# A fused RWKV-style attention and mixture-of-experts block: G's mixing product issued with K's and V's, and two moves in TensorE's order

## The chip, the cores and the metric

The kernel runs on one core of one Trainium2 chip. The metric is the device time of one execution in microseconds. The time before is 851.65 us, the median of three runs (851.43, 851.65 and 857.47).

## The reference, cut to what matters

There are 32 sequences of 256 tokens with 128 channels. Each token goes through an attention block with a recurrent state and then through a routed feed-forward block; each has a residual and a layer norm.

```
delta = shifted - h
x0 = tanh((h + delta * x_proj_mu) @ xl_w1.T) @ xl_w2.T + xl_b2
x1 = tanh(x0).reshape(B, T, 5, 32)
mus = einsum('btnr,hnr->btnh', x1, x_out_w) + x_bias      # r, w, k, v, g
r, k, v, g = (h + delta * mu) @ weight.T                  # one mu and one weight each
w = tanh((h + delta * w_mu) @ w_w1.T) @ w_w2.T + w_b ;  wd = exp(-exp(w))
o_t = r_t S + sum(r_t * bonus * k_t) v_t ;  S = S * wd_t + k_t v_t^T
x = layernorm(x + (groupnorm(o) * silu(g)) @ o_w.T)
x = layernorm(x + shared_expert(x) + sum over the top 2 of 16 experts)
```

What matters here is the product that makes `mus`: five products of 32 ranks by 128 channels, one each for R, W, K, V and G. G's is the last of them. Its result is multiplied with delta, h is added, and the sum goes through `g_w` into the gate of the attention's output.

## The kernel before, in words

The first part of the kernel (some 500 us of it) handles 16 units u of two sequences, 512 tokens each. A unit goes through four stages: a (mixing, and the projections R, W, K, V, G), b (the recurrence, done as levels of halves inside chunks of 32 tokens plus a scan over the chunks), c (group norm, output product, layer norm, router) and f (the shared expert). The second part, the routed experts, and the last part, the sum and the norm, are not touched.

Each engine has its order written out by hand: `body(at)` lists calls, and `pipeline` runs the list once per iteration i from -4 to 18, where `at(d, op)` does op for unit i + d. On TensorE stage f is at unit i, stage c at i + 1, stage b at i + 2 and i + 3, and stage a at i + 3 and i + 4. So in one iteration TensorE works on five units by turns. From i = 0 to i = 12 all stages have work; before that there is no shared expert yet, and after that there is no new unit to mix. In the first iterations `fill` issues matmuls whose result nobody reads. Engines wait for one another by semaphores: `done(eng, name, u)` waits until `name` was signalled for unit u, `before(eng, name, u)` until it was for the unit before.

The names along TensorE's order that the change and the prediction touch (lines of the kernel before):

- `f_up(u, c)` (L555): chunk c of the shared expert's first product, into the PSUM bank `O1`. Chunks 1 to 3 wait for ScalarE's `f_hid` (L855), which reads the chunk before.
- `b_o_near(u)` (L487): the output's part from the same chunk of 32 tokens, 16 small matmuls into banks 2 and 3 of `psB`.
- `b_k_tok(u)` (L463): two transposes of the keys K into bank 0 of `psB`. It waits for `r32`, the end of GpSimd's fifth step `b_step(u, 4)` (L979, L981, L992), which scales K and R in place. ScalarE copies the turned keys to `k_tok` (L791).
- `a_mix_k_v(u)` (L341): the mixing products of K and V, into the banks P0 and P1 of `psP`. Each has 32 rows of weights: K's lie on partitions 64 to 95, V's on 96 to 127, and G's on 0 to 31.
- `b_kv(u)` (L475): the outer products of keys and values, 16 small matmuls into bank 1 of `psB`; waits for `k_tok`.
- `c_place(u)` (L530, L531): two small products of the router.
- `a_k(u)` (L332): the key projection into P0. ScalarE copies it to K (L758) and signals `k_done`.
- `a_mix_g(u)` (L341, with `adapt1b`): G's mixing product, into P1, once VectorE has read V's from there.
- `a_v(u)` (L419): the value projection into P0; it waits for `k_done`, since K lies there until ScalarE has copied it.
- `b_o_far(u)` (L497): the output's part from the state. `a_g(u)` (L425): the gate's projection, waits for `mixed4`, VectorE's sum for G (L1087, then L1098). `c_attn(u)` (L509): the output product, waits for `o_gated` (L1158).
- `b_level(u, 1)` and `b_level(u, 0)` (L455): waits for GpSimd's `r2` among others; `b_level(u, 0)` writes banks 0 and 1 of `psB`.

Every mixing product is followed on VectorE by a multiplication in place (`a_mul`, L1087) and an addition (`a_add`, L1098). A float32 matmul is issued by this kernel as one instruction, and the trace shows two records for it.

## Time and profile before

| | |
|---|---|
| median of three runs | 851.65 us |
| the profiled execution, its own time | 853.61 us |
| span of the profiled execution | 851.7 us |
| TensorE, VectorE, ScalarE, GpSimd busy | 93%, 63%, 56%, 64% of the span |
| mean granted TensorE clock | 0.978 of full speed |

The span is the time from the first to the last instruction of the profiled execution; 1.9 us of its own time lie outside of it. Times inside the trace are in microseconds from the start of the span. A row of the timeline holds instructions of one kind that follow each other: start, time, engine, line, and in brackets the idle time before them with what ended it.

### The profile page before, as it was taken

Reading aid. Unit: us, or ns where it says so; the run is one execution under the profiler, and the core shown is the slowest. Engines: PE = TensorE matmul, PEld = TensorE weight load, DVE = VectorE, ACT = ScalarE, POOL = GpSimd, SP = SyncE. Lnnn points to the kernel's source line nnn. Section 1 sums busy time; section 2 is a strip of 40 time slices with the busy share of each in tenths; the row PEclk is TensorE's granted clock in tenths of the full one; section 3 lists DMA queues with packets and bytes.
Section 4 is the critical chain, followed back from the end, with each engine's and each line's share of the span. In section 5 each row is a group of like instructions: output and inputs, shape, how many; then the busy total and the mean of one; then the engine's idle time right before and its main releaser. Section 6 shows DMA issues by size and latency. Waiting matters only on the chain.

```text
span 851.7 us, 27336 instructions
## 1 busy us (share of the span) xinstructions
PE 788.4 (93%) x8664; PEld 588.4 (69%) x8665; DVE 532.6 (63%) x1714; ACT 480.7 (56%) x1249; POOL 545.4 (64%) x678
## 2 busy tenths in 40 slices
PE   8999999999999999999987659999999999999994
PEld 5666565656565656555655437999999999999741
DVE  3547877777777876787765434555555555555366
ACT  1446666666666655666653413655656666656446
POOL 5456588878888787878876661555555554545544
PEclk9999999999999999999999979999999999999998
DMA  4001112210222021201112712322222222221094
GB/s 169 15 27 42 28 35 59 64 53 30 61 61 61 28 58 59 61 29 57 46 40 50 245 51 64 81 71 67 69 63 63 71 62 63 67 61 41 21 403 183
DMA packets 48269, 61.30 MB, mean 72 GB/s; under 512 B 8594, under 2 KB 33432, under 8 KB 48048
## 3 DMA queue, kind: packets, MB, share of 16 engines
q1 hardware_dynamic: 39200, 42.76, 16.9%
q0 software_dynamic: 8704, 17.06, 6.0%
q8 instruction: 55, 0.90, 0.5%
q14 instruction: 38, 0.31, 0.1%
q10 hardware_dynamic: 272, 0.26, 0.1%
HBM read 37.67 MB, written 23.43 MB: 72 GB/s over the span
## 4 chain that ended last, share of the span: by engine, by line
PE 72%; POOL 9%; issue 8%; DVE 3%; another core or an unknown queue 2%; ACT 2%; DMA 2%; SPq 1%; DVEq 0%; POOLq 0%; ACTq 0%
PE psO L638 15%; PE psB L626 15%; PE psO L555 7%; PE psP L341 4%; POOL w_ring L992 4%; PE psB L455 3%; PE psB L497 3%; POOL dispatched_rows L1012 3%; PE psO L346 2%; PE psP L419 2%; PE psP L359 2%; PE psB L487 2%; PE psB L475 2%; PE psP L332 2%
## 5 line engine op out<-in xcount | busy, mean ns | idle before, releaser
L1035 POOL DMA_INDIRECT expert_results<-yw_all,row_tail x144 | 147.5, 1024 | 151.8 <-ACT yw_all L906 121.7
L896 ACT ACTIVATE hide<-psB,w_ring 128x128 f32<-128x128 f32 x432 | 126.7, 365 | 86.2 <-DVE hide L1366 42.0
L1012 POOL DMA_INDIRECT dispatched_rows<-rows,slot x128 | 130.9, 1023 | 36.1 <-issue 32.1
L626 PE MATMUL psB<-x1T,w_ring 128*128 128x128 f32 x1152 | 142.1, 276 | 4.3 <-issue 3.6
L638 PE MATMUL psO<-w_sb,hide 128*128 x1152 | 143.2, 277 | 0.6 <-ACT hide L896 0.3
L626 PEld LDWEIGHTS psB<-x1T,w_ring 128*128 128x128 f32 x1152 | 134.2, 192 | 7.3 <-issue 6.8
L638 PEld LDWEIGHTS psO<-w_sb,hide 128*128 128x128 f32 x1152 | 134.2, 192 | 1.6 <-issue 1.1
L992 POOL TENSOR_TENSOR w_ring<-w_ring,tot 128x128 f32<-128x128 f32 (+2 forms) x160 | 118.0, 760 | 0.0
L1356 DVE COPY w_ring<-w_sb 128x516 f32 x144 | 56.4, 434 | 81.1 <-issue 81.1
L1087 DVE SCALAR_TENSOR_TENSOR psP<-psP,cols,delta 128x512 f32<-128x512 f32 x80 | 57.3, 753 | 66.0 <-PE psP L341 66.0
L855 ACT ACTIVATE hide<-psO,cols 128x512 f32<-128x512 f32 x64 | 44.1, 690 | 59.7 <-PE psO L555 44.9
L555 PE MATMUL psO<-x1T,mats 128*128 128x512 f32 x128 | 74.7, 667 | 2.4 <-ACT hide L855 1.4
L562 PE MATMUL psO<-mats,hide 128*128 128x128 f32 x512 | 68.3, 290 | 5.0 <-ACT hide L855 4.2
L979 POOL TENSOR_TENSOR tot<-tot 128x128 f32<-128x128 f32 (+4 forms) x80 | 21.5, 269 | 80.0 <-PE psB L455 29.1
L562 PEld LDWEIGHTS psO<-mats,hide 128*128 128x128 f32 x512 | 62.8, 201 | 11.4 <-ACT hide L855 6.6
L906 ACT ACTIVATE yw_all<-K,row_tail 128x128 f32<-128x128 f32 x144 | 49.9, 394 | 36.6 <-DVE K L1375 22.1
L1375 DVE TENSOR_TENSOR K<-psO,b_sb 128x128 f32<-128x128 f32 x144 | 35.1, 286 | 46.4 <-issue 31.2
L1098 DVE TENSOR_TENSOR mixed<-psP,hT 128x512 f32<-128x512 f32 x80 | 52.0, 682 | 2.1
L999 POOL TENSOR_TENSOR o_rstd<-o_var,minus_half 128x16 f32<-128x16 f32 x16 | 46.9, 2931 | 1.0 <-DVE o_var L1139 1.0
L1366 DVE TENSOR_SCALAR hide<-psB,w_ring 128x128 f32<-128x128 f32 x144 | 43.2, 341 | 1.3 <-PE psB L626 1.3
L455 PEld LDWEIGHTS psB<-w_ring,K 64*32 64x32 f32 x2048 | 19.6, 105 | 32.3 <-issue 31.0
L774 ACT ACTIVATE w_sb<-psP 32x512 f32<-32x512 f32 x64 | 37.4, 585 | 0.6
(204 smaller groups left out, 1381.0 us busy)
## 6 DMA issues: line engine op xcount, KB each, us to landing
rows<-dispatched_rows SPq DMA_DIRECT2D x144, 66.0 KB
w_sb<-expert_results SPq DMA_DIRECT2D x5, 1024.0 KB, 11.0
h_res<-in_hidden SPq DMA_DIRECT2D x16, 256.0 KB, 2.7
out<-w_sb SPq DMA_DIRECT2D x16, 256.0 KB, 3.5
hT<-in_hidden_t SPq DMA_DIRECT2D x15, 256.0 KB, 4.0
w_sb<-in_w SPq DMA_DIRECT2D x14, 256.0 KB, 4.2
expert_results<-yw_all,row_tail POOLq DMA_INDIRECT x144
w_sb<-in_w SPq DMA_DIRECT2D x2, 1032.0 KB
```

Of the source, the lines that this page charges most:

```text
L555: mm(O1, mat("shared_w1")[:, c * 128:(c + 1) * 128], x1T[u % 2][:, :], start=True, stop=True).then_inc(sem(f"hid_ps{c}"))
L562: last = mm(O1[:, j * 128:(j + 1) * 128], hid[:, c, j * 128:(j + 1) * 128], mat("shared_w2")[:, c * 128:(c + 1) * 128], start=(c == 0), st ...
L626: last = mm(up_ps(p)[:, c // 2, at:at + PART], w1b[w][s][:, c * 128:(c + 1) * 128], xTe[p][:, s * PART:(s + 1) * PART], start=True, stop=True)
L638: last = mm(psO[:, p, s * 128:(s + 1) * 128], hide[p][:, c, s * 128:(s + 1) * 128], w2_sb[:, bass.ds(es[s], 1), c, :].rearrange("p e c -> ...
L896: last = A(hide[p][:, c, s * PART:(s + 1) * PART], psB[:, 2 * p + c // 2, at:at + PART], ACT.Relu, bias=w1b[w][s][:, HIDDEN + c:HIDDEN + c ...
L906: last = A(yw[i][:, s, :], ye[p][:, s, :], ACT.Copy, scale=row_tail[:, i, s, 0:1])
L992: last = G.tensor_tensor(r, r, l, ALU.mult)
L1012: G.indirect_dma_start(rows_dram[:, :], bass.IndirectOffsetOnAxis(slot[u % 2][:, j, k:k + 1], 0), rows[k][u % 2][:, j, :], None).then_inc( ...
L1035: G.indirect_dma_start(back_dram[:, :], bass.IndirectOffsetOnAxis(row_tail[:, i, s, 1:2].bitcast(u32), 0), yw[i][:, s, :], None, bounds_ch ...
L1087: V.scalar_tensor_tensor(ps, ps, col(f"x_bias{n}"), delta[:, :, :], ALU.add, ALU.mult).then_inc(sem(f"mul{n}"))
L1098: V.tensor_tensor(mixed[MIX_BUF[n]][:, :, :], unflat(psP[MIX_BANK[n]]), hT[u % 2][:, :, 1:T + 1], ALU.add).then_inc(sem(f"mixed{n}"))
L1356: last = V.tensor_copy(w1b[w][s], w1_sb[:, bass.ds(es[s], 1), :].rearrange("p e n -> p (e n)"))
```

## The change

G's mixing product is issued right behind K's and V's (`a_mix_k_v_g`), and its result goes into bank 0 of `psB` instead of P1. Since that bank holds the turned keys of the unit before until ScalarE has copied them, the product gets a wait for `k_tok` of that unit (`before(pe, "k_tok", u)`). Ahead of it `b_k_tok` and `b_o_near` change places, so that the keys are turned first. `f_up(2)`, the shared expert's third chunk, moves from behind `a_v` to ahead of it, where `a_mix_g` stood. VectorE reads G's product from the new bank; its order, and those of the other engines, stay as they were.

```diff
-MIX_BANK = {MIX_W: 0, MIX_R: 1, MIX_K: 0, MIX_V: 1, MIX_G: 1}
...
+        mix_ps = {MIX_W: P0, MIX_R: P1, MIX_K: P0, MIX_V: P1, MIX_G: psB[:, 0, :]}
...
-            def a_mix_k_v(u):
+            def a_mix_k_v_g(u):
                 done(pe, "exp_w", u)
                 done(pe, "r_done", u)
                 pe.nop(nofuse=True)
-                mix(P0, MIX_K)
-                mix(P1, MIX_V)
+                mix(MIX_K)
+                mix(MIX_V)
+                before(pe, "k_tok", u)
+                mix(MIX_G)
...
-            def a_mix_g(u):
-                done(pe, f"mixed{MIX_V}", u)
-                mix(P1, MIX_G)
...
                 at(0, f_up, 0)
+                at(2, b_k_tok)
                 at(2, b_o_near)
-                at(2, b_k_tok)
                 at(3, fill, 5)
-                at(3, a_mix_k_v)
+                at(3, a_mix_k_v_g)
                 at(2, b_kv)
                 at(0, f_up, 1)
                 at(0, c_place)
                 at(3, fill, 10, 5, 5)
                 at(3, a_k)
-                at(3, a_mix_g)
+                at(0, f_up, 2)
                 at(3, a_v)
-                at(0, f_up, 2)
                 at(2, b_o_far)
...
-                ps = unflat(psP[MIX_BANK[n]])
+                ps = unflat(mix_ps[n])
                 V.scalar_tensor_tensor(ps, ps, col(f"x_bias{n}"), delta[:, :, :], ALU.add, ALU.mult).then_inc(sem(f"mul{n}"))
```

The first place is on TensorE in an iteration with all stages, from the shared expert's first chunk (L555, L553 after) to the outer products. Names in brackets are the signals that a row waits for; `adapt1a` and `adapt1b` are the ranks of K and V, and of G. Before:

```order
L555 MATMUL psO<-x1T,mats 128x512 [waits x1T]
L487 MATMUL psB<-w_sb,pair 32x128 [waits v_diag,pair3,pair4]
L463 MATMUL psB<-mats,K 128x128 [waits r32,pair4]
L341 MATMUL psP<-adapt1a,mats 128x512 [waits exp_w,r_done]
L341 MATMUL psP<-adapt1a,mats 128x512
L475 MATMUL psB<-w_sb,k_tok 32x4x32 [waits k_tok,v_diag]
```

After:

```order
L553 MATMUL psO<-x1T,mats 128x512 [waits x1T]
L461 MATMUL psB<-mats,K 128x128 [waits r32,pair4]
L485 MATMUL psB<-w_sb,pair 32x128 [waits v_diag,pair3,pair4]
L341 MATMUL psP<-adapt1a,mats 128x512 [waits exp_w,r_done]
L341 MATMUL psP<-adapt1a,mats 128x512
L341 MATMUL psB<-adapt1b,mats 128x512 [waits k_tok]
L473 MATMUL psB<-w_sb,k_tok 32x4x32 [waits k_tok,v_diag]
```

The turn, with its wait for `r32`, now stands directly behind the shared expert's chunk, and G's product stands third behind K's and V's.

The second place is on TensorE between the key projection (L332) and the state's part of the output (L497, L495 after). Before:

```order
L332 MATMUL psP<-mixed,mats 64x256 [waits mixed2]
L341 MATMUL psP<-adapt1b,mats 128x512 [waits mixed3]
L419 MATMUL psP<-v_wc,mixed 128x128 [waits mixed3,k_done]
L555 MATMUL psO<-x1T,mats 128x512 [waits hid1]
L497 MATMUL psB<-state,w_ring 128x32 [waits state]
```

After:

```order
L332 MATMUL psP<-mixed,mats 64x256 [waits mixed2]
L553 MATMUL psO<-x1T,mats 128x512 [waits hid1]
L417 MATMUL psP<-v_wc,mixed 128x128 [waits mixed3,k_done]
L495 MATMUL psB<-state,w_ring 128x32 [waits state]
```

Between the keys and the values one product stands as before, now the shared expert's chunk, and nothing stands any more between the values and the state's part.

## Rows read from the trace of the kernel before

**Rows 1.** Page, busy time; then TensorE's waits, 172 to 394: total, times, longest.

```profile
PE 788.4 (93%) x8664; PEld 588.4 (69%) x8665; DVE 532.6 (63%) x1714; ACT 480.7 (56%) x1249; POOL 545.4 (64%) x678
...
PE psP L419 <- issue: 5.4, 8, 0.7
PE psB L455 <- issue: 2.3, 8, 0.3
PE psB L455 <- POOL w_ring L992: 1.2, 7, 0.2
```

**Rows 2.** Timeline of TensorE, one iteration: start, us, engine, operation, idle before.

```profile
226.70 1.13 PE L555 MATMUL psO<-x1T,mats 128*128 128x512 f32 x2
227.75 1.08 PE L487 MATMUL psB<-w_sb,pair 128*32 128x128 f32 x32
228.77 0.44 PE L463 MATMUL psB<-mats,K 128*128 128x128 f32 x2
229.13 1.13 PE L341 MATMUL psP<-adapt1a,mats 32*128 32x512 f32 x4
230.19 1.08 PE L475 MATMUL psB<-w_sb,k_tok 128*32 128x128 f32 x32
...
232.74 0.65 PE L332 MATMUL psP<-mixed,mats 128*64 128x256 f32 x4
233.32 1.12 PE L341 MATMUL psP<-adapt1b,mats 32*128 32x512 f32 x2
235.12 1.13 PE L419 MATMUL psP<-v_wc,mixed 128*128 128x128 f32 x8 [0.68 <-issue]
236.09 1.02 PE L555 MATMUL psO<-x1T,mats 128*128 128x512 f32 x2
237.04 1.76 PE L497 MATMUL psB<-state,w_ring 64*128 64x32 f32 x28
...
239.70 1.05 PE L509 MATMUL psO<-mats,w_sb 128*128 128x128 f32 x8
240.68 0.46 PE L455 MATMUL psB<-w_ring,K 64*32 64x64 f32 x32
```

**Rows 3.** Timeline of ScalarE, the same iteration.

```profile
227.96 0.72 ACT L855 ACTIVATE hide<-psO,cols 128x512 f32<-128x512 f32 x1
229.32 0.45 ACT L791 ACTIVATE k_tok<-psB 128x128 f32<-128x128 f32 x2 [0.64 <-PE psB L463]
...
233.16 0.69 ACT L855 ACTIVATE hide<-psO,cols 128x512 f32<-128x512 f32 x1 [1.87 <-PE psO L555]
234.64 0.38 ACT L758 ACTIVATE K<-psP 128x256 f32<-128x256 f32 x1 [0.79 <-PE psP L332]
```

**Rows 4.** Timeline of GpSimd, the same iteration: fifth step, then first step of the next unit.

```profile
226.93 1.05 POOL L992 TENSOR_TENSOR w_ring<-w_ring,tot 128x512 f32<-128x512 f32 x1
...
237.35 1.52 POOL L992 TENSOR_TENSOR w_ring<-w_ring,tot 128x512 f32<-128x512 f32 x1
```

**Rows 5.** Timeline, all engines, second unit's first iteration (no shared expert yet).

```profile
42.90 1.05 POOL L992 TENSOR_TENSOR w_ring<-w_ring,tot 128x512 f32<-128x512 f32 x1
...
44.09 0.41 PE L463 MATMUL psB<-mats,K 128*128 128x128 f32 x2
...
48.42 1.12 PE L341 MATMUL psP<-adapt1b,mats 32*128 32x512 f32 x2
48.59 0.38 ACT L758 ACTIVATE K<-psP 128x256 f32<-128x256 f32 x1 [2.03 <-PE psP L332]
...
49.47 0.71 PE L419 MATMUL psP<-v_wc,mixed 128*128 128x128 f32 x4
```

**Rows 6.** VectorE: gating ahead of the output product, in the iteration of rows 2.

```profile
237.26 1.09 DVE L1158 SCALAR_TENSOR_TENSOR w_sb<-psO,gate 128x512 f32<-128x512 f32 x1 [0.56 <-ACT psO L816]
```

**Rows 7.** Windows, values to values, two iterations: busy of each engine, clock, DMA.

```profile
178.22:207.37 29.15, 28.01 (x370) 17.11 (x371) 21.36 (x64) 17.36 (x39) 22.68 (x30) 0.94 0.17 50
235.12:262.87 27.75, 26.59 (x371) 16.34 (x371) 21.57 (x62) 17.49 (x39) 23.08 (x30) 1.00 0.19 52
```

More of the change, by code:

```diff
@@ L333, in by_seq, with mix @@
                 return i
-            def mix(ps, n):
+            def mix(n):
                 if n < 4:
@@ L340, in mix @@
                 kw = {"tile_position": (96, 0)} if n == 3 else {}
-                mm(ps, w, a, start=True, stop=True, **kw).then_inc(sem(f"mix_ps{n}"))
+                mm(mix_ps[n], w, a, start=True, stop=True, **kw).then_inc(sem(f"mix_ps{n}"))
             def fill(u, *n):
@@ L379, in a_mix_w_r @@
                 pe.nop(nofuse=True)
-                mix(P0, MIX_W)
-                mix(P1, MIX_R)
+                mix(MIX_W)
+                mix(MIX_R)
             def a_decay_hid(u):
@@ L1097, in a_add @@
                 dve.nop(nofuse=True)
-                V.tensor_tensor(mixed[MIX_BUF[n]][:, :, :], unflat(psP[MIX_BANK[n]]), hT[u % 2][:, :, 1:T + 1], ALU.add).then_inc(sem(f"mixed{n}"))
+                V.tensor_tensor(mixed[MIX_BUF[n]][:, :, :], unflat(mix_ps[n]), hT[u % 2][:, :, 1:T + 1], ALU.add).then_inc(sem(f"mixed{n}"))
             def a_gate(u):
```

## The prediction

> **What bounds the kernel now.** I read the page's busy times first, then TensorE's list of waits, then the timeline of one full iteration, engine by engine. TensorE is busy for 93% of the span, no other engine for more than 64% [rows 1]. A full iteration takes 27.75 us from one unit's values to the next, and TensorE's matmuls fill 26.59 us of them [rows 7]. The list of waits is short: over 222 us, eight iterations, it has 5.4 us ahead of the values (L419), 2.3 and 1.2 us ahead of level products (L455), and little else [rows 1]. So the first part of the kernel is a chain on TensorE. What is taken from its order is gained one for one as long as no signal from another engine comes late, and what is added to it is lost.
>
> One wait must be read with care. The values start at 235.12 after 0.68 us of idle time [rows 2]. ScalarE copies the keys at 234.64 to 235.02, and the values start 0.10 us after that [rows 2, 3]. But the copy itself starts 1.25 us after the modelled end of the key projection (232.74 + 0.65 = 233.39), and the shared expert's `f_hid` at 233.16 is late as well, after 1.87 us of idle time [rows 3]. The results of this stretch arrive later than the starts suggest. Whether TensorE is really at rest before 235.12 or still works off what it was given can't be read. It need not be: in both readings the values are released by the copy of the keys.
>
> **The change part by part.** All durations are steps from start to start in the timeline.
>
> 1. G's product leaves its place between keys and values, and `f_up(2)` takes it. The slot behind the values disappears: 237.04 - 236.09 = 0.95 us [rows 2]. Does the start of the values move? `f_up(2)` waits for `f_hid` of the chunk before, which ends at 233.85 [rows 3]; with 0.1 us to TensorE it starts at 233.95, takes 0.95, and ends at 234.90. The values wait for the keys until 235.12 anyway. So the late start of the chunk costs nothing, with 0.2 us to spare. Were that cover gone, each 0.1 us beyond it would cost 0.1 us a unit. Gain 0.95 us a unit.
>
> 2. G's product stands behind K's and V's. The two of them take 1.06 us together (229.13 to 230.19) [rows 2], and G's alone took 1.05 us (48.42 to 49.47) [rows 5]. So two products on different 32 partitions run at the same time. G's weights lie on a third group, and its result goes to a bank that neither of the others writes. Bounds: nothing, if it runs beside them like V's beside K's; 1.05 us, if its own wait or the third set of weights makes it run alone. I take the lower end, 0.01 us, since the pair of rows 2 is the same case with one product less.
> The Trainium skill has a rule for this ("TensorE: Matmul & The Clock Gate", Part 3, "The mechanism"): products whose weights sit in different row groups overlap, each further one adding about 4 ns. By it the third product costs nothing that shows; for the pair the trace agrees (1.06 us for two, 1.05 us for one). No row shows three with a wait in between.
>
> 3. The new wait of G's product. With the turn first (next point), the keys are turned at 228.12 and done 0.36 us later, at about 228.5. ScalarE is at `f_hid` until 227.96 + 0.72 = 228.68 and copies for 0.45 us, to 229.13, or 229.27 at TensorE. K's product starts at 228.12 + 0.36 + 1.02 = 229.50 [rows 2, 3]. So the wait is over 0.2 us before it is asked for. Behind it are `b_kv` (which waited for the same signal before) and everything else on TensorE. Cost nothing; if the copy came 0.3 us later, 0.1 us.
>
> 4. The keys are turned ahead of `b_o_near`. The turn waits for GpSimd's fifth step, which ends at 226.93 + 1.05 = 227.98 [rows 4]. In the second unit's first iteration the turn really waited for that step: 42.90 + 1.05 = 43.95, and the turn started at 44.09, 0.14 us later [rows 5]. Before, `b_o_near` (1.02 us, 227.75 to 228.77) covered this wait. Now the turn could start at 227.75 and must wait until 228.12: a new stall of 0.37 us a unit, ahead of which nothing can be slipped, since `b_o_near` is queued behind the waiting turn. It does not shrink with the shorter iteration, as GpSimd's fourth and fifth steps start from TensorE's own level products. Bounds: 0 if GpSimd were done by 227.75, 1.02 if it were as late as in rows 5. I take 0.37.
>
> 5. What may be late next. The level product at 240.68 waits for GpSimd's `r2`, which ends at 237.35 + 1.52 = 238.87 [rows 2, 4]. Now it would start 0.58 us earlier, at 240.10, while `r2` moves 0.37 us later with the keys, to 239.24, 239.38 with its signal: 0.7 us to spare. The output product at 239.70 moves to 239.12; its input ends at 237.26 + 1.09 = 238.35 and moves by up to 0.37 to 238.72, 238.86 with the signal [rows 2, 6]: 0.26 us to spare, the thinnest cover of all.
>
> A full iteration: -0.95 + 0.01 + 0.37 = -0.57 us. There are 13 of them (i = 0 to 12), so -7.4 us.
>
> 6. The iterations with the second and the third unit's keys, ahead of the shared expert, go the other way. There the turn waited for GpSimd already [rows 5], so `b_o_near`, which was hidden under that wait, now comes behind it: +1.02 us. With G's product gone the values wait for the copy of the keys alone: 48.59 + 0.38 + 0.10 = 49.07 instead of 49.47, -0.40 us [rows 5]. Net +0.62 us each, +1.2 us for both. The first unit and the last turn, where only a part of the change acts, I leave at nothing; each is good for some tenths of a microsecond.
>
> Sum: -7.4 + 1.2 = -6.2 us. The profiled execution (853.61 us) would become 847.4 us. It is 1.96 us above the median of the runs shown, 851.65 us; against that, the time is 845.4 us.
>
> **A term that I can't place.** Between 178.22 and 207.37 an iteration took 29.15 us with a mean granted clock of 0.94, against 27.75 us at 1.00 [rows 7]: a stretch at 1.2 instead of 2.4 GHz, for 1.4 us. Of the eight iterations in that part of the trace two have one. A changed rhythm can bring one or two more or fewer, so the sum stands at plus or minus 1.4 us to 2.8 us for this alone.
>
> **The rivals.**
>
> Turning first costs nothing. If GpSimd's fifth step moved forward with the rest, only points 1 and 2 would be left: 13 x -0.94 = -12.2, with the early units +1.2: 840.6 us. For it: GpSimd is busy 64% of the span. Against it: the fifth step starts from TensorE's last level product and is 0.23 us late for the new place in the only full iteration that I measured.
>
> Another engine takes over. If the output product must wait for the gating (0.26 us to spare), or the values for the shared expert's chunk (0.2 us), the gain stops at about what is spare: an iteration then gains 0.2 us or less, 13 x -0.2 + 1.2 = -1.4: 850.2 us. For it: the thin covers. Against it: those signals hang on TensorE's own products and mostly move with them.
>
> G's product runs half alone: it adds 0.53 us, half of its 1.05. Then an iteration is -0.95 + 0.53 + 0.37 = -0.05, thirteen make -0.7, and the two early units +1.2 + 2 x 0.53 = +2.3: +1.6, 853.3 us.
>
> Slower: G's product runs alone behind its semaphore wait. The place is `a_mix_k_v_g`, the price 1.05 us a unit. An iteration is then -0.95 + 1.05 + 0.37 = +0.47, thirteen make +6.1, the two early ones +1.2 + 2 x 1.05 = +3.3: 861.0 us. With x for the third product the sum is 13 (x - 0.58) + 1.2 + 2x, so the kernel becomes slower than before from x = 0.42 us on. For it: no row shows a third product, nor one behind a wait of its own. Against it: the pair.
>
> That the change doesn't do what it says: the order shows the products where they should be, and TensorE's rows are fixed, so only the overlap is open, which is the two rivals above.
>
> **How the numbers follow.** Forecast 0.59, with its own range of 842 to 849 us. Turning first is free 0.11. Another engine takes over 0.14. Half alone 0.08. Alone 0.08. About 1% is what a measurement of this kernel can tell from no change: below 843.1 or above 860.2 us. Below 843.1 lie the first rival and a fourth or so of the forecast, where two fewer stretches at the low clock help: 0.11 + 0.15 = 0.26. Above 860.2 us lies the larger half of the last: 0.05. The rest, 0.69, is within 1%. The range from 839.5 to 853.5 us holds the forecast, the free turn, the takeover and the half overlap, and leaves out the last rival.
>
> **What would show it.** In the profile of the changed kernel K's, V's and G's product should be one row of six records that takes about 1.07 us. A wait of 0.3 to 0.4 us should stand ahead of the turn, ended by GpSimd's L992, in every full iteration. The values should still follow the copy of the keys by 0.1 us, the state's part should follow the values directly, and an iteration should take 27.2 us. The forecast is wrong if the outer products start later than 1.2 us after K's product (rivals three and four), if the turn doesn't wait (rival one), or if the output product or the values have a new wait in front of them (rival two).

## The result, and the profile after

The changed kernel takes 879.2 us (median of ten runs, 874.94 to 886.12), the kernel before 852.61 us beside it (ten runs, 851.11 to 857.47). The ratio is 1.0315, with a 95% interval of 1.0279 to 1.035: 3% slower, where 845.4 us was forecast. The profiled execution of the changed kernel took 869.1 us (span 867.2). Three of the ten runs (883.59, 884.81 and 886.12 us) lie over 1.5% above the fastest execution, at a lower mean granted clock (0.939 to 0.948); the median of the other seven is 877.77 us, still 3% slower.

GpSimd sends the tokens' rows to their experts by indirect DMAs, each with a table that names the place of every row (`c_scatter`, L1009 of the changed kernel, L1012 of the kernel before); they are called scatters from here on. First the windows, from one turn of the keys to the next (columns as in rows 7). In the changed kernel: the first iteration with all stages, which has only two scatters, near its end; a full iteration, with eight; and one with a stretch at a low clock.

```profile
87.31:112.67 25.36, 25.04 (x370) 15.94 (x371) 20.74 (x61) 17.18 (x39) 16.50 (x25) 1.00 0.16 42
229.32:258.47 29.15, 26.21 (x371) 16.36 (x371) 21.53 (x62) 17.36 (x39) 22.83 (x31) 1.00 0.18 50
345.77:377.91 32.14, 30.01 (x370) 19.45 (x371) 21.52 (x62) 17.37 (x40) 22.81 (x31) 0.84 0.16 45
```

The same two kinds of iteration in the kernel before:

```profile
90.39:116.45 26.06, 26.06 (x374) 16.13 (x371) 20.70 (x60) 17.37 (x38) 16.53 (x25) 1.00 0.14 40
228.77:256.52 27.75, 26.59 (x374) 16.33 (x371) 21.58 (x61) 17.49 (x38) 23.07 (x31) 1.00 0.19 52
```

This is most of the case in five rows. The iteration with two scatters has the same instructions on TensorE as the later ones, and there the change does what it was forecast to do: 25.36 instead of 26.06 us, -0.70. In every later iteration GpSimd issues six scatters more, 6.3 us of busy time (22.83 against 16.50). There the kernel before loses 1.69 us (27.75) and the changed one 3.79 us (29.15). TensorE's idle time (the stretch less its busy time) grows from 1.16 to 2.94 us. At a granted clock of 1.00 the loss lies in how the two kernels bear the scatters.

TensorE's timeline of the changed kernel, to be laid beside [rows 2]:

```profile
227.90 1.12 PE L553 MATMUL psO<-x1T,mats 128*128 128x512 f32 x2
229.32 0.41 PE L461 MATMUL psB<-mats,K 128*128 128x128 f32 x2 [0.29 <-POOL w_ring L989]
229.66 1.08 PE L485 MATMUL psB<-w_sb,pair 128*32 128x128 f32 x32
230.67 0.70 PE L341 MATMUL psP<-adapt1a,mats 32*128 32x512 f32 x2
230.68 0.69 PE L341 MATMUL psB<-adapt1b,mats 32*128 32x512 f32 x1
...
231.74 1.08 PE L473 MATMUL psB<-w_sb,k_tok 128*32 128x128 f32 x32
232.75 1.13 PE L553 MATMUL psO<-x1T,mats 128*128 128x512 f32 x2
...
234.28 0.65 PE L332 MATMUL psP<-mixed,mats 128*64 128x256 f32 x4
235.99 1.10 PE L553 MATMUL psO<-x1T,mats 128*128 128x512 f32 x2 [1.06 <-issue]
237.77 1.13 PE L417 MATMUL psP<-v_wc,mixed 128*128 128x128 f32 x8 [0.69 <-issue]
```

Down to 234.28 everything is as forecast. The three mixing products lie beside each other: the outer products (L473) start 1.07 us after K's. The turn waits for GpSimd's fifth step, which costs 229.32 - 228.95 = 0.37 us if the chunk takes 1.05 us from 227.90, as it does in [rows 2]. What was not forecast is that `f_up(2)` starts 1.71 us after the keys' projection, with 1.06 us of idle time ahead of it, and the values 3.49 us after it. Before, the values started 2.38 us after it, and the forecast left that as it was. What it waits for is on ScalarE and VectorE:

```profile
235.16 0.69 ACT L852 ACTIVATE hide<-psO,cols 128x512 f32<-128x512 f32 x1 [3.40 <-PE psO L553]
237.29 0.38 ACT L755 ACTIVATE K<-psP 128x256 f32<-128x256 f32 x1 [1.44 <-remote]
```

```profile
235.13 0.69 DVE L1127 TENSOR_TENSOR_SCAN state<-chunk_decay,psB 128x256 f32<-128x256 f32 x1 [0.60 <-remote]
```

VectorE's state scan needs the outer products. They end at 232.82 by their row and the scan starts at 235.13, 2.3 us later; VectorE was idle for the last 0.60 us of that. `f_hid` (L852) starts 1.3 us after the modelled end of its chunk (232.75 + 1.13 = 233.88), where it was 0.8 us in the kernel before. The keys' projection ends at 234.93 and ScalarE copies it at 237.29, 2.4 us later (1.25 us in [rows 3]). ScalarE had nothing else to do. So results of TensorE reach the others late, and later than before. GpSimd in the same stretch:

```profile
228.13 1.04 POOL L989 TENSOR_TENSOR w_ring<-w_ring,tot 128x512 f32<-128x512 f32 x1
229.13 2.93 POOL L996 TENSOR_TENSOR o_rstd<-o_var,minus_half 128x16 f32<-128x16 f32 x1
232.26 1.06 POOL L1009 DMA_INDIRECT dispatched_rows<-rows,slot  x1 [0.20 <-issue]
233.63 0.96 POOL L1009 DMA_INDIRECT dispatched_rows<-rows,slot  x1 [0.30 <-issue]
234.89 0.96 POOL L1009 DMA_INDIRECT dispatched_rows<-rows,slot  x1 [0.30 <-issue]
236.16 1.08 POOL L1009 DMA_INDIRECT dispatched_rows<-rows,slot  x1 [0.31 <-issue]
```

The late results of this stretch are all of products that run beside these four rows. In the kernel before the first scatter starts at 231.07 and the outer products at 230.19: they start 0.88 us ahead of it. Here they start 0.52 us ahead. The scatters hang on GpSimd's fifth step through `c_o_rstd`, and now TensorE's products do too, through the turn. The 0.37 us that TensorE now waits ahead of the turn is the 0.36 us by which the outer products have moved towards the scatters.

The list of waits of the changed kernel, 172 to 400 us (total, times, longest), beside [rows 1]:

```profile
ACT hide L852 <- PE psO L553: 32.4, 16, 3.4
...
ACT K L755 <- remote: 11.4, 8, 1.4
PE psO L553 <- issue: 8.3, 8, 1.1
```

The last of these rows is the new wait ahead of `f_up(2)`, eight times 1.0 us.

A second loss lies further on, in `b_level(u, 0)`, the 32 records with `R_near` and `K_near`. In the kernel before, in the changed kernel, and in run 5 below, where GpSimd issues no scatters:

```profile
241.00 0.48 PE L455 MATMUL psB<-R_near,K_near 64*32 64x128 f32 x8
241.80 0.68 PE L455 MATMUL psB<-R_near,K_near 64*32 64x128 f32 x24 [0.33 <-issue]
242.41 0.65 PE L359 MATMUL psP<-hT,xl_cur 128*64 128x256 f32 x4
```

```profile
242.79 0.48 PE L453 MATMUL psB<-R_near,K_near 64*32 64x128 f32 x7
243.69 0.43 PE L453 MATMUL psB<-R_near,K_near 64*32 64x128 f32 x6 [0.42 <-issue]
244.44 0.64 PE L453 MATMUL psB<-R_near,K_near 64*32 64x128 f32 x19 [0.32 <-issue]
245.00 0.65 PE L359 MATMUL psP<-hT,xl_cur 128*64 128x256 f32 x4
```

```profile
229.10 0.68 PE L467 MATMUL psB<-R_near,K_near 64*32 64x128 f32 x32
229.72 0.65 PE L371 MATMUL psP<-hT,xl_cur 128*64 128x256 f32 x4
```

From its start to that of the next product it takes 1.41 us before, 2.21 us in the changed kernel and 0.62 us in run 5. It breaks off in its middle, where it waits for no semaphore, so here TensorE itself is held up, and not only its signals. A pair of scatters starts 1.98 us ahead of it in the kernel before (239.02) and 1.12 us ahead in the changed one (241.67). Both times GpSimd's next step starts 1.51 us after the copy of the keys has ended (236.53 and 239.18), and the pair follows its last part; TensorE now comes 0.86 us sooner, as the slot behind the values is gone.

Laid side by side, the 1.40 us that an iteration loses against the kernel before are +0.34 from the shared expert's first chunk to the keys, +1.11 from the keys to the values, -0.86 for the slot behind the values, and +0.80 in `b_level(u, 0)`.

From the trace's record of when each semaphore changed I took, for each product that signals, the time from its modelled end to its signal. Products with no scatter within 1.5 us have 0.01 to 0.11 us, in every kernel. The late ones, in us (iter: a full iteration at a granted clock of 1.00; "-": on time, up to 0.15 us):

```
                 iter   turn  mixes  outer  f_up(1)  keys  values  level 1st  level 4th
before           27.75   -     -     1.06    0.73    1.14   0.56     0.85       1.91
changed          29.15   -     -     2.19    1.18    2.25    -       1.66       1.92
```

(On level products: the first of the next unit and the fourth. The router's product, L529 or L531, is late as well, 0.98 us before and 1.40 us in the changed kernel.) Not every product beside a scatter is late; runs 3 and 8 below have cases.

The run-to-run part: the profiled execution is 10 us below the median. Mean granted clock and time go together over its executions, with exceptions of a few microseconds: 869.1 us at 0.970, 871.37 at 0.969, 874.94 at 0.962, 878.26 and 880.14 at 0.949, 886.12 at 0.939. The kernel before, on another chip, lies at 846.91 to 850.69 us with 0.975 to 0.982. In the trace the iteration from 345.77 has a mean of 0.84 and takes 3.0 us more than its neighbours at 1.00: TensorE was busy for 5.38 of the 6.00 us from 346 and 2.93 of the 4.00 us from 352, and from 356 to 364 the granted clock is 0.50, the lower level (1.2 GHz). So on top of the idle time the changed kernel spends more of its time at the lower level, and that differs from execution to execution. The traces show 15.5 us of the 26.6 us between the medians; the rest is between executions.

### The profile page after: what moved, and what is told of

The parts are those of the page before. It is cut to its first block, busy times and chain, and to the rows that moved or that the text cites. A ratio compares the mean times of both kernels' runs of the same rounds, so it can differ in the third digit from the quotient of the medians.

```text
span 867.2 us, 27336 instructions
## 1 busy us (share of the span) xinstructions
PE 784.6 (90%) x8664; PEld 592.2 (68%) x8665; DVE 534.7 (62%) x1714; ACT 478.4 (55%) x1249; POOL 540.9 (62%) x678
## 3 DMA queue, kind: packets, MB, share of 16 engines
q0 software_dynamic: 8704, 17.06, 5.9%
## 4 chain that ended last, share of the span: by engine, by line
PE 72%; POOL 11%; issue 9%; DVE 3%; another core or an unknown queue 2%; ACT 2%; SPq 1%; DMA 0%; POOLq 0%; DVEq 0%; ACTq 0%
PE psB L623 15%; PE psO L635 15%; POOL w_ring L989 6%; PE psO L553 5%; PE psB L453 4%; PE psB L495 3%; POOL dispatched_rows L1009 3%; PE psP L341 2%; PE psP L423 2%; PE psO L346 2%; PE psP L417 2%; PE psP L359 2%; PE psB L485 2%; PE psB L473 2%
## 5 line engine op out<-in xcount | busy, mean ns | idle before, releaser
L1009 POOL DMA_INDIRECT dispatched_rows<-rows,slot x128 | 127.9, 999 | 35.6 <-issue 31.6
L989 POOL TENSOR_TENSOR w_ring<-w_ring,tot 128x128 f32<-128x128 f32 (+2 forms) x160 | 121.5, 780 | 0.0
L1084 DVE SCALAR_TENSOR_TENSOR psP<-psP,cols,delta 128x512 f32<-128x512 f32 x64 | 45.4, 754 | 67.0 <-PE psP L341 67.0
L553 PE MATMUL psO<-x1T,mats 128*128 128x512 f32 x128 | 72.8, 651 | 14.9 <-issue 13.5
L852 ACT ACTIVATE hide<-psO,cols 128x512 f32<-128x512 f32 x64 | 43.9, 685 | 73.8 <-PE psO L553 59.1
L553 PEld LDWEIGHTS psO<-x1T,mats 128*128 128x128 f32 x128 | 19.5, 192 | 35.5 <-issue 35.3
L1095 DVE TENSOR_TENSOR mixed<-psP,hT 128x512 f32<-128x512 f32 x64 | 40.9, 680 | 0.0
```

The costliest lines, as they stand in the source:

```text
L553: mm(O1, mat("shared_w1")[:, c * 128:(c + 1) * 128], x1T[u % 2][:, :], start=True, stop=True).then_inc(sem(f"hid_ps{c}"))
L989: last = G.tensor_tensor(r, r, l, ALU.mult)
L1009: G.indirect_dma_start(rows_dram[:, :], bass.IndirectOffsetOnAxis(slot[u % 2][:, j, k:k + 1], 0), rows[k][u % 2][:, j, :], None).then_inc( ...
```

## The experiments

The theory (S): the edit that hurts is the turn ahead of `b_o_near`. Through the 0.37 us it moves TensorE's products against the scatters that GpSimd issues, and results of products beside a scatter come late. The rivals in turn: the third mixing product or its bank (G), the time GpSimd needs (B), and the mere order of the edits. Each kernel was timed beside the kernel before on its chip: 849.15 us (1, 3, 5, 6, the first to be run), 848.8 us (2, 4, 7, 8), 855.75 us (9 to 11). Across chips the ratios are to be compared.

**1. The turn first, alone.**

```diff
 kernel before
-                at(2, b_o_near)
                 at(2, b_k_tok)
+                at(2, b_o_near)
```

> The kernel before, with only the keys turned ahead of the near product. Theory S (scatters): what TensorE finishes while GpSimd issues an indirect DMA arrives late; turning first moves the outer products 0.37 us later against GpSimd's scatters, so that they miss the gap after the first one and come 2.2 us late as in the changed kernel instead of 1.1 us. Then ScalarE's f_hid after them starts about 1.9 us later than the pattern of before, the copy of K as well, and the time is 868 to 882 us. Rival G (third product): the lateness comes from three mixing products in a row, two alone make 1.1 us; then this kernel is as forecast for the turn alone, +0.37 us x 13 + 1.0 x 2 = 7 us, 857 to 861 us, and f_hid waits no longer than before.

Measured: 874.0 us, ratio 1.0286 (1.0244 to 1.0329). S holds, G falls: this one swap makes nearly the whole loss in the total, with G's product where it was, and the outer products' signal is 2.18 us late. The loss is made up in another way, though. With two scatters an iteration takes 26.41 us, 0.35 more than before (the turn's wait); with eight 28.45 at a clock of 1.00, 0.70 more than before and not 1.40, and six of twelve have a lower clock, which makes the larger part of the loss in this trace. `b_level(u, 0)` takes 1.38 us, as before: with the slot behind the values still there, the scatters stand to it as they did.

**2. The changed kernel with the old order of turn and near product.**

```diff
 changed kernel
-                at(2, b_k_tok)
                 at(2, b_o_near)
+                at(2, b_k_tok)
```

> The changed kernel with the near product ahead of the turn again; G's product stays behind K's and V's and the third chunk ahead of the values. G's product must then wait for the copy of the turned keys, 0.8 us after K's has started, and the outer products start about 0.8 us later than before. Theory S: they then run into the first scatter by more than with the turn first, come about 2 us late, and the time is 865 to 885 us: undoing the turn alone does not help. Rival (the wait for GpSimd at the turn is itself the cause of the loss): with the turn undone the loss goes, 845 to 852 us.

Measured: 883.44 us, ratio 1.0406 (1.0361 to 1.045). The turn's wait is gone, but G's product now waits for the copy of the keys behind it, and the outer products come late once more, relative to the scatters: 2.53 us to their signal, 29.85 us an iteration. What hurts is therefore not the turn's place as such but a delay between GpSimd's fifth step and the outer products, which brings more of them under the first scatter (they start 0.19 us ahead of it). With two scatters an iteration of this order takes 25.68 us, 0.32 more than the changed kernel's and 0.38 less than before.

**3. One scatter pair ahead of `c_o_rstd` in GpSimd's order, in the changed kernel.**

```diff
 changed kernel
                 at(3, b_step, 4)
-                at(2, c_o_rstd)
                 at(0, c_scatter, 1)
+                at(2, c_o_rstd)
                 at(0, c_scatter, 2)
```

> The changed kernel, with GpSimd's first two scatters ahead of the power for the group norm (o_rstd), so that the stretch of the outer products has the power (2.9 us, no DMA) beside it and not the first two scatters. Theory S: the outer products and the shared expert's second chunk are no longer late, state and f_hid follow within 0.3 us; only K's copy may still be late by the second pair. Time 845 to 864 us. Rival G: the outer products stay 2.2 us late, time 872 to 882 us as the changed kernel.

Measured: 839.65 us, ratio 0.9903 (0.9872 to 0.9933). Faster than both kernels (the changed one has 1.0315), and by more than S allowed. TensorE, and GpSimd beside it:

```profile
248.35 0.41 PE L461 MATMUL psB<-mats,K 128*128 128x128 f32 x2 [0.30 <-POOL w_ring L989]
...
250.77 1.22 PE L473 MATMUL psB<-w_sb,k_tok 128*32 128x128 f32 x32
...
254.10 1.13 PE L553 MATMUL psO<-x1T,mats 128*128 128x512 f32 x2
255.06 1.05 PE L417 MATMUL psP<-v_wc,mixed 128*128 128x128 f32 x8
```

```profile
248.36 1.01 POOL L1009 DMA_INDIRECT dispatched_rows<-rows,slot  x1 [0.15 <-issue]
249.67 1.00 POOL L1009 DMA_INDIRECT dispatched_rows<-rows,slot  x1 [0.30 <-issue]
250.69 2.95 POOL L996 TENSOR_TENSOR o_rstd<-o_var,minus_half 128x16 f32<-128x16 f32 x1
253.82 1.03 POOL L1009 DMA_INDIRECT dispatched_rows<-rows,slot  x1 [0.18 <-issue]
```

The wait ahead of the turn stays, 0.30 us. But the first two scatters now run beside the near product and the mixing products, which nobody waits for closely, and the outer products, the second chunk and most of the keys' projection fall under `o_rstd`. The third chunk (254.10) and the values (255.06) follow without idle time, although the other two scatters (253.82 and 255.16) run beside them.

**4. The same edit in the kernel before.**

```diff
 kernel before
-                at(2, c_o_rstd)
                 at(0, c_scatter, 1)
+                at(2, c_o_rstd)
```

> The kernel before with GpSimd's first two scatters ahead of the power for the group norm, the same edit as in c_after_pool. Theory S: outer products, second chunk and K's copy are no longer late, the values lose their 0.68 us of waiting, an iteration takes 27.0 to 27.2 us, 838 to 844 us, so that the change on top of it (839.65 us) brings no more than 2 us. Rival: the new order of GpSimd only helps the changed kernel, 848 to 852 us.

Measured: 861.22 us, ratio 1.0137 (1.0096 to 1.0177). Slower, where S had forecast a gain and its rival no change. In the kernel before the turn comes 0.6 us later after GpSimd's fifth step, and lands under the scatters itself:

```profile
256.28 1.01 POOL L1012 DMA_INDIRECT dispatched_rows<-rows,slot  x1 [0.15 <-issue]
...
256.91 0.44 PE L463 MATMUL psB<-mats,K 128*128 128x128 f32 x2
...
259.77 1.08 PE L475 MATMUL psB<-w_sb,k_tok 128*32 128x128 f32 x32 [1.36 <-ACT k_tok L791]
```

```profile
259.18 0.45 ACT L791 ACTIVATE k_tok<-psB 128x128 f32<-128x128 f32 x2 [2.40 <-remote]
```

ScalarE gets the turned keys 1.8 us after their modelled end, and the outer products wait 1.36 us. My expectation had counted only the products that were late so far, not those that the scatters would come to lie on. The mechanism is S's own. With this order of GpSimd the whole change pays: a ratio of 0.9903 against 1.0137. Which of its edits does it was not tested.

**5 and 6. Scatters out of the way: plain transfers by SyncE.** In the kernel before and in the changed one, each scatter is replaced by a plain transfer of the same 128 rows to a fixed place, issued by SyncE (routing the rows to their experts is left out, and the second part reads from the fixed places).

```diff
 c_scatter
-                    G.indirect_dma_start(rows_dram[:, :], ..., rows[k][u % 2][:, j, :], None)
 c_rows, called in SyncE's order
+                        at = k * CAP + PART + (u * TILES + j) * 128
+                        sp.dma_start(rows_dram[at:at + 128, :], rows[k][u % 2][:, j, :])
```

> The kernel before without any indirect DMA on GpSimd in the first part: the same rows are written by plain DMAs of SyncE to fixed places, and the tiles of the second part are read from there, so the routing by expert is left out, but not the work. Theory S: no late results; the values no longer wait 0.68 us and the level products not 0.33 us, an iteration takes 26.7 us, time 836 to 842 us. Rival G (or any theory in which the scatters have no part): 849 to 854 us, with the values waiting as before.

> The changed kernel with the same replacement (plain DMAs of SyncE, routing left out). Theory S: the change then gives what was forecast or more, 0.6 to 0.95 us an iteration against the kernel before with the same replacement, so 824 to 834 us, and the outer products are in time. Rival G: the outer products are still 2.2 us late and it is 20 us or more slower than the kernel before with the same replacement.

Measured: 822.49 us (ratio 0.9674, 0.9645 to 0.9703) and 814.4 us (0.9588, 0.9564 to 0.9612). Without scatters the change is worth -8.1 us. Iterations take 26.05 and 25.36 us (one of 26.25, two of 25.55 and 25.69), as with two scatters in the originals; no signal is late, and the clock is 1.00 in all of them. Both totals are 13.5 and 9.6 us under the lower end of what S expected: it had counted 0.33 us of idle time at the level products, where the kernel before loses 0.79 us in `b_level(u, 0)` (1.41 against 0.62) and another 0.2 us ahead of the last level product.

**7 and 8. The scatters a little later.** In the changed kernel GpSimd computes two (four) small products into a spare buffer between `c_o_rstd` and the scatter, 0.35 us (0.67 us) together: more work, nothing less. The first scatter starts 0.32 us (0.63 us) later against the outer products.

```diff
 changed kernel
                 at(2, c_o_rstd)
+                at(0, c_delay)
                 at(0, c_scatter, 1)
 c_delay
+                for i in range(2):          (4 in run 8)
+                    G.tensor_tensor(spare[:, 8 * i:8 * i + 8], mat("ident")[:, 0:8], mat("ident")[:, 0:8], ALU.mult)
```

> The changed kernel with two small GpSimd products (0.2 us each, their result unread) after the power, so that all later scatters of the iteration start 0.4 to 0.5 us later against the outer products, about where they stood before. Theory S: the outer products get out after the first scatter, 1.1 to 1.3 us late instead of 2.2 us, and the time falls although work is added: 846 to 862 us. Rival (lateness does not depend on where the scatters stand): 877 to 884 us.

> The same with four small products, 0.8 to 0.9 us. Theory S: the outer products end ahead of the first scatter and are not late at all; what runs into the scatters now is the shared expert's second chunk and the router's products. Time 842 to 860 us. Rival: 880 to 890 us, since GpSimd has more to do.

Measured: 852.13 us (ratio 1.0027, 1.0006 to 1.0048) and 847.87 us (0.9987, 0.9971 to 1.0003). Added work makes the changed kernel faster, from a ratio of 1.0315 to one of 1.0. With two, the outer products' signal is 1.01 us late, as in the kernel before, and the iteration takes 28.0 us. With four it is on time, and so are chunk and keys (27.7 us); what stays are the first level product, 2.33 us late, and the fourth, 1.91.

Run 8 also shows that a scatter beside a product is not enough. TensorE, GpSimd and ScalarE:

```profile
253.75 1.08 PE L474 MATMUL psB<-w_sb,k_tok 128*32 128x128 f32 x32
254.77 1.12 PE L554 MATMUL psO<-x1T,mats 128*128 128x512 f32 x2
```

```profile
254.91 1.08 POOL L1018 DMA_INDIRECT dispatched_rows<-rows,slot  x1 [0.18 <-issue]
```

```profile
257.08 0.38 ACT L756 ACTIVATE K<-psP 128x256 f32<-128x256 f32 x1 [0.38 <-PE psP L333]
```

Four scatters follow each other from 254.91 to 259.82, beside both chunks, the keys and the values, and all of these are on time. The outer products had ended by then. Where the outer products themselves are overtaken by the first scatter (the kernel before, the changed one, runs 1, 2 and 7), they and some of what follows are late. The other late stretches of the traces begin in the same way, in a group of many small matmuls (the near product in runs 3, 4 and 11, the level products everywhere). Not every such group is late: the state's part, which starts at 258.83 with the fourth scatter, has 0.2 us. All this is read off the traces; no run changed the size of the products. The group `b_level(u, 0)` takes the longer, the less time the pair of scatters starts ahead of it: 0.99 us at 2.38 us ahead (run 4), 1.38 to 1.41 at 1.98 (run 1 and the kernel before), 1.80 at 1.50 (run 3), 2.05 at 1.36 (run 11), 2.21 at 1.11 (the changed kernel), 2.75 at 0.50 (run 8), and 0.6 to 0.7 us without scatters.

**9. GpSimd busy, but with arithmetic.** As 5, with a power of four numbers a row (1.0 us) in the place of each scatter.

```diff
 c_scatter of run 5
+                for k in range(TOPK):
+                    G.tensor_tensor(spare[:, u % 2, 8 * j + 4 * k:8 * j + 4 * k + 4], mat("ident")[:, 0:4], mat("ident")[:, 0:4], ALU.pow)
```

> The kernel before, its scatters replaced by SyncE's plain transfers as in e_before_sp (822.5 us), and in the place of each scatter GpSimd computes for about as long as it used to issue: one power of 4 numbers a row, about 1.0 us, into a spare buffer. Routing rows by expert is left out. Theory S (what delays TensorE's results is GpSimd issuing scatters, not GpSimd being busy): the results stay on time, and since GpSimd is late only where its steps are, the time stays near 822.5: 820 to 832 us. Rival B (the time GpSimd loses is what costs, whatever it does in it): most of the 27 us come back, 840 to 852 us.

Measured: 822.89 us, ratio 0.9616 (0.959 to 0.9642); 26.05 us an iteration, no late signal. B falls: GpSimd about as busy as with its scatters (22.44 us an iteration against 23.07) costs nothing.

**10. GpSimd issues plain transfers.** The transfers of 5, issued by GpSimd where the scatters were.

```diff
 c_scatter
-                    G.indirect_dma_start(rows_dram[:, :], ..., rows[k][u % 2][:, j, :], None)
+                    at = k * CAP + PART + (u * TILES + j) * 128
+                    G.dma_start(rows_dram[at:at + 128, :], rows[k][u % 2][:, j, :])
```

> The kernel before, each scatter replaced by a plain transfer of the same 128 rows to a fixed place, issued by GpSimd at the same place of its order. Routing rows by expert is left out. It tells apart two forms of theory S. S1 (any transfer that GpSimd issues delays the results): 845 to 853 us, with ScalarE's keys copy still late by about 1 us. S2 (only the scatters with their table of rows do): near e_before_sp, 820 to 832 us, and no late copies. In between, with delays shorter by as much as the issue is shorter than 1.0 us, would mean that the length of the issue is what counts.

Measured: 816.93 us, ratio 0.9539 (0.9509 to 0.9569); 26.05 us, no late signal. S2 holds. GpSimd, and TensorE beside it:

```profile
219.62 2.22 POOL L1013 DMA_DIRECT2D dispatched_rows<-rows  x4
```

```profile
219.98 1.12 PE L555 MATMUL psO<-x1T,mats 128*128 128x512 f32 x2
...
223.14 1.16 PE L419 MATMUL psP<-v_wc,mixed 128*128 128x128 f32 x8
```

Four issues take 2.22 us together, the end of the outer products and the chunk run beside them, and the values follow without idle time. (Its ratio is 0.0135 below that of run 5 at the same iterations. The difference lies behind the last turn: 390.6 us at a mean clock of 0.98 against 396.8 us at 0.96.) It is the scatter with a table of rows that delays results, not any transfer by GpSimd, nor the bytes and packets moved: GpSimd's queue has 8704 packets and 17.06 MB in this run as in the kernel before. What is not told apart is whether the table matters, the longer issue (1.0 us against 0.6 us), or the places that the rows go to.

**11. The near product in halves, on top of run 3.**

```diff
 run 3
+                at(2, b_o_near, 0)
                 at(2, b_k_tok)
-                at(2, b_o_near)
+                at(2, b_o_near, 1)
```

> c_after_pool (839.65 us) with b_o_near in two halves of about 0.51 us: one ahead of the turn, where TensorE waits 0.3 us for GpSimd's fifth step, and one behind it. Theory (TensorE's chain sets the time, and the turn's wait is a hole in it): the first half fills the wait and moves the turn by 0.51 - 0.37 = 0.14 us at most, the iteration gets 0.2 to 0.37 us shorter, 834 to 838 us. Rival: the later turn brings its result under the scatters, which now start earlier, as in d_before_pool (whose turn came 1.02 - 0.37 us later than c_after_pool's): 845 to 861 us, with a wait of ScalarE's k_tok copy for a remote signal.

Measured: 856.09 us, ratio 1.0 (0.9982 to 1.0018). The rival wins. In the iteration with only three scatters, at its end, the hole is filled as hoped (25.23 us, 0.13 less than 25.36); with eight it takes 28.40 instead of 27.13. TensorE and ScalarE:

```profile
255.31 0.64 PE L485 MATMUL psB<-w_sb,pair 128*32 128x128 f32 x16
255.88 0.44 PE L461 MATMUL psB<-mats,K 128*128 128x128 f32 x2
...
258.33 1.12 PE L341 MATMUL psB<-adapt1b,mats 32*128 32x512 f32 x2 [0.38 <-issue]
```

```profile
257.83 0.45 ACT L789 ACTIVATE k_tok<-psB 128x128 f32<-128x128 f32 x2 [1.65 <-PE psB L461]
```

The scatters start at 255.69. In run 3 the turn starts 0.01 us before the first of them and is on time; here it starts 0.19 us behind it and its signal is 1.4 us late. Two tenths of a microsecond go with more than a microsecond. They need not be the cause: in run 11 the first half of the near product, 16 records of small matmuls, now runs ahead of the turn and into the scatter.

The iterations at a clock of 1.00, in us, with the lateness of the signals as above (level products, values, the router's and G's product left out; "few": the iteration with two or three scatters, at its end; "all": those with eight; runs 5, 6, 9 and 10 have no scatters at all):

```
                          few       all      turn  mixes  outer  f_up(1)  keys
before                    26.06      27.75     -     -     1.06    0.73    1.14
changed                   25.36      29.15     -     -     2.19    1.18    2.25
1  turn first             26.41      28.45     -     -     2.18    1.82    1.52
2  near first             25.68      29.85     -     -     2.53    1.52    2.62
3  scatter pair early     25.36      27.13     -    0.45    -       -       -
4  same, kernel before    26.05      28.08   1.75   0.75    -       -       -
5  before, SyncE          26.06      26.05     -     -      -       -       -
6  changed, SyncE         25.36      25.36     -     -      -       -       -
7  0.3 us later           25.35      28.02     -     -     1.01     -      1.09
8  0.6 us later           25.36      27.73     -     -      -       -       -
9  arithmetic             26.05      26.05     -     -      -       -       -
10 plain, GpSimd          26.05      26.05     -     -      -       -       -
11 halves                 25.23      28.40   1.42   0.69    -       -       -
```

## Why the prediction was wrong

**The chain and the removed slot (point 1).** Right where nothing is late: the slot is gone, and `f_up(2)` and the values follow each other in the changed kernel's iteration of 87.31 and in run 6.

**The step that failed** is also in point 1: "So the late start of the chunk costs nothing, with 0.2 us to spare", with what stands ahead of it, "The results of this stretch arrive later than the starts suggest. ... It need not be". I saw the late results in [rows 3], 1.25 us between product and copy, took their size as given, and built a cover of 0.2 us on it. It was not a fixed property of the stretch. It depends on where the products lie against GpSimd's scatters. With the 0.37 us of point 4 the start of the chunk slipped from 1.21 us behind the keys' projection (233.95 - 232.74 by the forecast) to 1.71 us, and that of the values from 2.38 to 3.49 us: 1.11 us an iteration that the working had at nothing.

**The third product (points 2 and 3).** Right: 1.07 us for three against 1.06 us for two, and no wait ahead of G's. The Trainium skill ("TensorE: Matmul & The Clock Gate", Part 3, "The mechanism") has products in different row groups overlap, each further one adding about 4 ns. The three in this trace agree: their rows start at 230.67 and 230.68, and the third adds 0.01 us.

**The turn (point 4).** Its own price was right: 0.37 us in the trace, 0.35 us in run 1 (26.41 - 26.06). Its second effect, the shift against the scatters, is what brought the loss of the failed step, and the working had no term for it. The -0.94 us of G's product and the slot was not to be had in full without the turn first either: in run 2 G's product waits for the copy of the keys, and only 0.38 us of the 0.94 are left.

**What is late next (point 5).** The two covers that I named held: the output product (L507) starts without a wait, and GpSimd's `r2` is done at 241.51, 0.96 us ahead of the level product that needs it (242.47). But the level products had no term beyond that wait, though [rows 1] showed 2.3 us of idle time ahead of them. `b_level(u, 0)` went from 1.41 to 2.21 us, 0.80 us an iteration, since the removed slot brought it nearer to the next pair of scatters: run 1, which keeps the slot, has 1.38 us, and run 2, which lacks it, 2.20. This is a second term that was put at nothing.

**The early iterations (point 6).** +0.62 us each was forecast. The first took 23.28 us against 22.70, +0.58; the second 23.67 against 23.60, +0.07. The trace of the kernel before also reaches its first turn 3.7 us later (44.09 against 40.36; 40.80 us in run 5, which has the same order): its first product on the data starts 1.8 us later (8.00 against 6.25), and the clock is at a mean of 0.66 from 7 to 12 us. That is part of its own 853.61 us and no part of the change.

**The sum.** Per full iteration -0.57 was forecast; -0.70 is what the change is worth without scatters, since the values then start 0.09 us sooner behind the keys as well, and 814.4 against 822.49 us, -8.1 us, stands against the forecast -6.2. With scatters it is +1.40, and the low clock comes on top. Over the twelve intervals from the second full turn on, the trace gives 355.60 against 335.94 us, +19.7: 12 x 1.40 = 16.8 in iterations as such; the remaining 2.9 us are about the difference in stretches at the lower clock. The span grew by 15.5 us only, as the kernel before had lost 3.7 us at its start.

**The rivals.** "Another engine takes over" named the right place, "the values for the shared expert's chunk", at 850.2 us; but it let the gain stop there and had no mechanism that turns it into a loss. The rival for slower, G's product alone, did not occur.

What stays open: why an indirect scatter holds TensorE up, which products it touches, and the rule for how long. The delay is from 0.4 to 2.6 us, it is no plain sum of the overlap, and products beside a scatter can be on time (runs 3 and 8). In `b_level(u, 0)` the products themselves are held; for the late signals elsewhere the rows don't tell whether it is the products or only their signals. The three other scatter pairs of an iteration were not moved; 27.13 against 25.36 us says that the scatters cost 1.8 us an iteration still, 1.1 us of it in `b_level(u, 0)` (1.80 against 0.67).

## What to carry to other kernels

When a trace shows an engine that starts a microsecond after the product it waits for has ended, with nothing else to do, find out what lies beside it before building on that interval: it is a cost with a place of its own, and a move of some tenths can double it. The same holds for idle time inside a run of products that waits for nothing. Compare the same iteration with and without the suspected neighbour, if the program has both; here the iteration with two scatters at its end had the answer (26.06 against 27.75 us) in the trace of the kernel before. On such a kernel the order of GpSimd is worth as much as that of TensorE: moving one pair of scatters took the changed kernel from 1.0315 to 0.9903 of the time before.

## What the hardware showed that was not expected

- A GpSimd scatter with a table of rows (1.0 us each, 0.30 us apart) can delay the signals of TensorE's products beside it by 0.4 to 2.6 us. In these traces the late stretches begin in a group of many small matmuls that runs while a scatter is issued; chunk, keys and values beside the four scatters of run 8 are on time. Arithmetic of the same length on GpSimd, plain transfers issued by GpSimd (four in 2.22 us), and the same bytes issued by SyncE don't: 816.9 to 822.9 us against 849 to 856 us for the kernel before on the same chips.
- The rows of TensorE hardly show it. Most keep their modelled length; it is seen in the idle time of the engines that wait (3.40 us on ScalarE ahead of `f_hid`), in the time at which signals change, and in breaks inside a group that waits for nothing (0.42 and 0.32 us in `b_level(u, 0)`, which takes 2.21 us instead of 0.6 to 0.7).
- Executions of one kernel differ by the granted clock: the changed kernel ran between 869.1 us at a mean of 0.970 and 886.12 us at 0.939. Of the eleven full iterations up to the last turn, those with a mean below 1.00 are none in the four runs without scatters (5, 6, 9, 10) and in runs 3, 8 and 11, one in run 7, two in the kernel before, three in the changed one, four in run 4, five in run 2, six in run 1. Idle time alone doesn't order them: an iteration has 1.3 to 1.5 us of it in runs 8 and 11 and 1.2 us in the kernel before.
